# GpSimd instead of VectorE applies the causal mask in a fused attention and feed-forward layer

## The chip, the cores and the metric

The kernel runs on all 8 cores of one Trainium2 chip. Each core does the same program on its own data and there is no exchange between cores. The metric is the device time in microseconds of the slowest core. TensorE is called PE here, VectorE DVE, ScalarE ACT, GpSimd POOL, and the queue that issues the transfers SP.

## The reference, cut to what matters

```python
# x: (2, 2048, 256), 16 heads of 16 channels
def attn(x, W_attn, W_k2, W_proj):                    # x is layer-normalised
    q, k = split(x @ W_attn); v = heads(x)
    scores = einsum('bhtd,bhsd->bhts', q, k) / sqrt(16)
    attn = softmax(where(tril, scores, -1e9))         # the causal mask
    y = einsum('bhts,bhsd->bhtd', attn, v)
    e = v[:, :, 1:] - y[:, :, :-1]
    k2 = heads(x[:, :-1] @ W_k2); q2 = q[:, :, 1:]
    qa = -leaky_relu(-q2 / 4, 0.02); ka = sigmoid(0.02 * k2 / 4)
    y2 = tril(qa @ ka^T) @ e                          # shifted by one token
    return merge(y) @ W_proj + merge(y2) @ W_proj
x = x + layernorm(attn(layernorm(x)))
x = x + layernorm((silu(xn @ wg.T) * (xn @ wu.T)) @ wd.T)   # 768 hidden, weights int / 127
```

## The kernel before, in words

Each core makes 512 output rows of one of the two sequences. It works over a window of 2048 tokens that ends with its own rows. The window is taken in blocks of 512 tokens (stretches 0 to 2), and the last block, whose rows the core writes out, in two halves of 256 queries (stretches 3 and 4). A stretch has four groups `q` of four heads, so there are 20 groups: 0 to 3 for stretch 0, 4 to 7, 8 to 11, and 12 to 19 for the two halves.

A group runs over units. In stretches 0 to 2 a unit is one chunk of 128 keys against 512 queries (4, 8 and 12 units a group); in the halves a unit holds two chunks against 256 queries each (7 and 8 units). For every unit and each half of the four heads, PE makes the scores in PSUM (`scores`, L972), ACT takes the exponential into the tile `probs` in SBUF (L555, 128x1024 at full width, less where the causal corner leaves queries out), and two units later (`LAG = 2`) PE multiplies them with the values (`values`, L989). `probs` is a ring of three units (`PRING`).

Where a chunk lies on the diagonal, the 128 queries that meet their own keys have to be masked, for two heads at a time: a tile of 128 partitions by 2x128. DVE does it by taking the minimum with the constant tile `causal`, which holds 0 where the key is later than the query and the largest float elsewhere (`mask`, L760). There are four diagonal chunks in a group of stretches 0 to 2, in its last four units, and two in a group of the halves, both in its last unit: 8 and 4 mask instructions a group, 128 in all. `values` waits for the count `masked` before it reads such a unit.

Each engine's order is written out by hand. `schedule()` names the extra steps that are done after each unit (`steps_after`), and each engine does its own part of a step when its loop comes to that unit: X transposes the normalised block, S makes q and k and splits them into parts that go through DRAM, F makes the features `ka`, R finishes them (DVE takes a reciprocal, L905, POOL multiplies, L493), T transposes a group's result and divides it (DVE L751, L767 to L775), after which POOL subtracts it from the next values (L502, into `e_padded`), G and M multiply that with the features, A, Y, P, E, N, U, D, Z belong to the core's own rows. POOL's loop also converts the three feed-forward weights, each at a fixed unit (`CONVERT`, L532). On DVE the steps of a unit came first and its masks after them. At the start of each stretch DVE loads a flag and branches on it (L947, L948).

## Time and profile before

| | us |
|---|---|
| median of 3 runs (lowest, highest) | 431.29 (430.91, 432.61) |
| the profiled execution's own time | 435.24 |
| its span, first to last instruction, slowest core (core 4) | 433.3 |
| spans of the other seven cores | 425.0 to 429.1 |
| PE matmul busy | 386.0 (89%) |
| ACT busy | 303.5 (70%) |
| DVE busy | 226.3 (52%) |
| POOL busy | 60.8 (14%) |

All times of the trace are those of core 4. A busy PE is not a PE at its peak, since matmuls are pipelined and their ends are modelled. The chain that ended last is PE 65%, ACT 12%, DVE 12%, "issue" 9%. The stretches begin at about 36, 77, 149, 251 and 312 us of the trace, and after about 396 us only the tail of the own rows remains. In rows of the timeline the columns are start, duration in us, engine, line, operation, out<-in, count, and in brackets the idle time before the first of them and what ended it.

### The profile page before, as it was taken

What the parts mean: (1) busy time and instruction counts of PE and PEld (TensorE: products, weight loads), DVE (VectorE), ACT (ScalarE), POOL (GpSimd) and SP (SyncE); (2) the same over time, 40 slices, a digit from 0 to 9 for tenths busy, and PEclk for the clock granted to TensorE, in tenths of its full rate; (3) what the DMA queues carried; (4) which work ended last, traced back from release to release, by engine and by line L of the source; (5) the groups of instructions that cost most, each with busy time, mean ns of one, the idle gap of its engine ahead of it and who ended that gap; (6) DMA issues with size and microseconds to landing.
All of it is one profiled execution on the core that took longest, in us unless ns stands there. A gap on an engine that the chain in (4) does not pass through costs nothing.

```text
span 433.3 us, 8980 instructions; the slowest of 8 cores (425.0 to 433.3 us)
## 1 busy us (share of the span) xinstructions
PE 386.0 (89%) x3490; PEld 168.7 (39%) x3490; DVE 226.3 (52%) x597; ACT 303.5 (70%) x372; POOL 60.8 (14%) x74
## 2 busy tenths in 40 slices
PE   7777999798989989899998989999999997997982
PEld 2333344222325323233332234554455543545452
DVE  3566376586562496443554223323326687754645
ACT  1136467769776898778989899889886895492041
POOL 6004022220102031000410011010000012100010
PEclk9788899989999999999999999999999998999998
DMA  6678324302180002303303262420100000000000
GB/s 152 112 223 205 113 68 130 88 2 73 44 226 14 13 26 75 104 7 85 86 2 110 80 154 74 129 45 6 40 8 2 8 2 8 2 26 2 0 2 28
DMA packets 35557, 27.85 MB, mean 64 GB/s; under 512 B 10913, under 2 KB 34722, under 8 KB 35490
## 3 DMA queue, kind: packets, MB, share of 16 engines
q1 hardware_dynamic: 35506, 27.19, 23.3%
q8 instruction: 30, 0.49, 0.5%
q14 instruction: 21, 0.17, 0.2%
HBM read 16.69 MB, written 10.49 MB: 63 GB/s over the span
## 4 chain that ended last, share of the span: by engine, by line
PE 65%; ACT 12%; DVE 12%; issue 9%; DMA 2%; DVEq 0%; ACTq 0%; SPq 0%
PE o_ps L989 22%; PE s_ps L972 14%; ACT probs L555 9%; PE aux_ps L1044 8%; PE aux_ps L1052 4%; PE aux_ps L1071 4%; PE s_ps L1184 2%; PE aux_ps L1062 2%; DMA x_block<-in_x 2%; PE aux_ps L1117 2%; PE aux_ps L1126 1%; DVE e_padded L868 1%; PE aux_ps L1094 1%; DVE probs L760 1%; PE aux_ps L1099 1%
## 5 line engine op out<-in xcount | busy, mean ns | idle before, releaser
L555 ACT ACTIVATE probs<-s_ps 128x1024 f32<-128x1024 f32 (+3 forms) x312 | 272.3, 929 | 45.1 <-PE s_ps L972 43.1
L989 PE MATMUL o_ps<-probs,v_and_one 128*32 128x256 f32 (+3 forms) x1728 | 152.0, 449 | 4.0 <-DVE probs L760 2.6
L972 PE MATMUL s_ps<-q_stack,k_stack 52*128 52x256 f16 (+3 forms) x864 | 112.2, 308 | 13.6 <-ACT probs L555 12.4
L972 PEld LDWEIGHTS s_ps<-q_stack,k_stack 52*128 52x128 f16 x864 | 33.1, 93 | 137.6 <-ACT probs L555 96.8
L760 DVE TENSOR_TENSOR probs<-probs,causal 128x256 f32<-128x256 f32 x128 | 54.5, 462 | 24.9 <-ACT probs L555 24.4
L989 PEld LDWEIGHTS o_ps<-probs,v_and_one 128*32 128x32 f32 x1728 | 41.1, 109 | 46.8 <-issue 32.3
L502 POOL TENSOR_TENSOR e_padded<-v_next,y_padded 128x256 f32<-128x256 f32 (+1 forms) x20 | 12.9, 643 | 197.8 <-DVE y_padded L775 181.9
L1044 PE MATMUL aux_ps<-xn_t,w_all 128*128 128x512 f32 x64 | 36.3, 699 | 0.5 <-ACT xn_t L573 0.5
L580 ACT ACTIVATE parts_sb<-aux_ps,part_scale 128x512 f16<-128x512 f32 x16 | 11.0, 688 | 21.2 <-PE aux_ps L1044 21.2
L663 DVE SCALAR_TENSOR_TENSOR parts_sb<-aux_ps,part_scale,parts_sb 128x512 f16<-128x512 f32 x16 | 12.0, 750 | 26.4 <-ACT parts_sb L580 26.2
L905 DVE RECIPROCAL ka_exp<-ka_exp 128x256 f32<-128x256 f32 x12 | 20.3, 1725 | 4.5 <-issue 4.5
L493 POOL TENSOR_SCALAR ka_tokens<-ka_exp,valid 128x256 f32<-128x256 f32 x16 | 14.9, 934 | 49.2 <-DVE ka_exp L905 29.9
L751 DVE COPY o_t<-o_ps 128x512 f32<-128x512 f32 (+1 forms) x20 | 11.6, 578 | 15.3 <-PE o_ps L989 11.3
L1071 PE MATMUL aux_ps<-e_padded,ka_tokens 128*128 128x64 f32 x128 | 18.4, 282 | 0.0
L1044 PEld LDWEIGHTS aux_ps<-xn_t,w_all 128*128 128x128 f32 x64 | 12.4, 214 | 14.1 <-issue 12.5
L1071 PEld LDWEIGHTS aux_ps<-e_padded,ka_tokens 128*128 128x128 f32 x128 | 15.9, 191 | 3.6 <-issue 3.2
L1052 PE MATMUL aux_ps<-w_all,xn_t 128*128 128x256 f32 x64 | 17.2, 418 | 0.0
L918 DVE SCALAR_TENSOR_TENSOR local_products<-aux_ps,qa_unscale,before 128x512 f32<-128x512 f32 x16 | 12.0, 748 | 9.9 <-PE aux_ps L1085 9.6
L481 POOL TENSOR_SCALAR ka_exp<-ka_exp 128x512 f32<-128x512 f32 x6 | 9.2, 1534 | 53.4 <-ACT ka_exp L593 53.4
L1062 PE MATMUL aux_ps<-ident_f,o_t 128*128 128x128 f32 x64 | 11.2, 287 | 5.4 <-DVE o_t L751 5.4
L597 ACT CAST x1n_t_hi<-aux_ps 128x512 f16<-128x512 f32 x2 | 1.2, 582 | 20.7 <-PE aux_ps L1109 20.7
L767 DVE TENSOR_SCALAR inv_sum<-aux_ps 128x16 f32<-128x16 f32 (+1 forms) x20 | 3.4, 168 | 20.7 <-PE aux_ps L1062 20.5
(130 smaller groups left out, 335.2 us busy)
## 6 DMA issues: line engine op xcount, KB each, us to landing
parts_dram<-parts_sb SPq DMA_DIRECT2D x20, 256.0 KB, 2.2
k_stack<-parts_dram SPq DMA_DIRECT2D x16, 192.0 KB, 3.5
q_stack<-parts_dram SPq DMA_DIRECT2D x16, 192.0 KB, 3.7
parts_dram<-parts_sb SPq DMA_DIRECT2D x20, 128.0 KB, 1.9
x_block<-in_x SPq DMA_DIRECT2D x4, 512.0 KB, 7.2
xn_dram<-xn_block SPq DMA_DIRECT2D x4, 512.0 KB, 5.0
v_next<-xn_dram SPq DMA_DIRECT2D x12, 128.0 KB, 2.7
ka_stack<-parts_dram SPq DMA_DIRECT2D x4, 192.0 KB, 3.6
```

What stands on the lines that cost most here:

```text
L493: nc.gpsimd.tensor_scalar(kan[:, n % 2, i], kex[:, i], valid[:, tile:tile + 1], None, ALU.mult).then_inc(kan_ready, 1)
L502: nc.gpsimd.tensor_tensor(e[:, 0:k, :, 0:D], vnext[:, q % 2, 0:k].rearrange("p i (j d) -> p i j d", d=D), y[:, 0:k, :, 0:D], ALU.subtract) ...
L555: nc.scalar.activation(pr[:, unit % PRING, half, :, t0:t1], s_ps[:, 2 * half:2 * half + 2, t0:t1], ACT.Exp, scale=exp_scale).then_inc(prob ...
L663: last = nc.vector.scalar_tensor_tensor(hi_lo[:, s, 1], src, scale, hi_lo[:, s, 0], ALU.mult, ALU.subtract).then_inc(lo_ready, 1)
L760: nc.vector.tensor_tensor(tile, tile, causal[:].unsqueeze(1).to_broadcast([P, 2, P]), ALU.min).then_inc(masked, 1)
L905: nc.vector.reciprocal(kex[:, i], kex[:, i]).then_inc(inverse_ready, 1)
L972: last = nc.tensor.matmul(s_ps[:, 2 * half + odd, at + t0:at + LEN[q]], ks[of, pair, chunk * P:(chunk + 1) * P], qs[of, pair, OFF[q] + t0: ...
L989: last = nc.tensor.matmul(o_ps[PAD * j:PAD * (j + 1), q % 2, t0:LEN[q]], va[:, chunk, v0:v0 + PAD], pr[:, unit % PRING, j // 2, j % 2, at ...
L1044: last = nc.tensor.matmul(bank, w[:, k, c0:c0 + P], xt[:, k], start=(k == 0), stop=(k == KT - 1))
L1052: last = nc.tensor.matmul(bank[:, i * C:(i + 1) * C], xt[:, k, tok], w[:, k, 0:C], start=(k == 0), stop=(k == KT - 1))
L1062: last = nc.tensor.transpose(bank[:, i * P:(i + 1) * P], ot[:, i * P:(i + 1) * P], idf[:])
L1071: last = nc.tensor.matmul(bank[:, r * CG:(r + 1) * CG], kan[:, n % 2, c0 + c, m * P:(m + 1) * P], e[:, c, :, 0:D], start=(c == 0), stop=(c ...
```

## The change

The masks move from DVE's program to POOL's. For each diagonal tile POOL issues `affine_select` in place: it keeps the element where query minus key index is at least 0 and writes 0 elsewhere, so no constant tile is read. The tile `causal`, its transfer and its array are gone, and the waits for the constants count six transfers and not seven (96 and not 112). In POOL's loop the masks of a unit come first, ahead of the weight conversion and of all other steps of that unit. The waits of the masks (`probs_ready`) and what they signal (`masked`) stay the same.

```diff
+                def mask(q, u):
+                    unit = FIRST[q] + u
+                    for half in range(2):
+                        pool.wait_ge(probs_ready, 2 * unit + half + 1)
+                        for at, chunk in chunks_of(q, u):
+                            t0 = at + first_query(q, chunk)
+                            tile = pr[:, unit % PRING, half, :, t0:t0 + P]
+                            nc.gpsimd.affine_select(tile, tile, [[0, 2], [1, P]], ALU.is_ge, fill=no_weight, base=0, channel_multiplier=-1).then_inc(masked, 1)
...
+                no_weight = pool.to_reg(0.0)
                 for unit in range(-1, ALL + 1):
+                    q = max([p for p in range(GROUPS) if FIRST[p] <= unit], default=0)
+                    if 0 <= unit < ALL and PACK[q] * (unit - FIRST[q]) >= DIAG[q]:
+                        mask(q, unit - FIRST[q])
                     if unit in CONVERT:
...
-                def mask(q, u):
-                    unit = FIRST[q] + u
-                    for half in range(2):
-                        dve.wait_ge(probs_ready, 2 * unit + half + 1)
-                        for at, chunk in chunks_of(q, u):
-                            t0 = at + first_query(q, chunk)
-                            tile = pr[:, unit % PRING, half, :, t0:t0 + P]
-                            nc.vector.tensor_tensor(tile, tile, causal[:].unsqueeze(1).to_broadcast([P, 2, P]), ALU.min).then_inc(masked, 1)
...
                         for name, args in steps_after(FIRST[q] + u):
                             step(name, args)
-                        if PACK[q] * u >= DIAG[q]:
-                            mask(q, u)
```

POOL in stretch 0, before. `ka_tokens` and `ka_exp` are the features, `v_and_one` the values, `e_padded` the next values minus the result.

```order
L493 TENSOR_SCALAR ka_tokens<-ka_exp,valid 128x256 x4
L474 COPY v_and_one<-xn_block 128x4x16x16
L481 TENSOR_SCALAR ka_exp<-ka_exp 128x512
L502 TENSOR_TENSOR e_padded<-v_next,y_padded 128x16x16
L481 TENSOR_SCALAR ka_exp<-ka_exp 128x512
L502 TENSOR_TENSOR e_padded<-v_next,y_padded 128x16x16 x2
L493 TENSOR_SCALAR ka_tokens<-ka_exp,valid 128x256 x4
```

The same piece of POOL after the change, in which L502 is the select and the subtraction is L511.

```order
L493 TENSOR_SCALAR ka_tokens<-ka_exp,valid 128x256 x4
L502 AFFINE_SELECT probs<-probs 128x2x128 x4
L474 COPY v_and_one<-xn_block 128x4x16x16
L502 AFFINE_SELECT probs<-probs 128x2x128 x10
L481 TENSOR_SCALAR ka_exp<-ka_exp 128x512
L502 AFFINE_SELECT probs<-probs 128x2x128 x2
L511 TENSOR_TENSOR e_padded<-v_next,y_padded 128x16x16
L502 AFFINE_SELECT probs<-probs 128x2x128 x2
L481 TENSOR_SCALAR ka_exp<-ka_exp 128x512
L502 AFFINE_SELECT probs<-probs 128x2x128 x6
L511 TENSOR_TENSOR e_padded<-v_next,y_padded 128x16x16
L502 AFFINE_SELECT probs<-probs 128x2x128 x8
```

All 32 masks of stretch 0 now stand between POOL's feature and subtraction steps.

POOL at the start of the halves, before: the conversions of the weights stand between the subtractions.

```order
L502 TENSOR_TENSOR e_padded<-v_next,y_padded 128x16x16 x2
L532 CAST w_gate_sb<-w_int 128x1536
L502 TENSOR_TENSOR e_padded<-v_next,y_padded 128x8x16
L532 CAST w_up_sb<-w_int 128x1536
L502 TENSOR_TENSOR e_padded<-v_next,y_padded 128x8x16
L532 CAST w_down_sb<-w_int 128x1536
```

After:

```order
L511 TENSOR_TENSOR e_padded<-v_next,y_padded 128x16x16
L502 AFFINE_SELECT probs<-probs 128x2x128 x4
L545 CAST w_gate_sb<-w_int 128x1536
L511 TENSOR_TENSOR e_padded<-v_next,y_padded 128x8x16
L545 CAST w_up_sb<-w_int 128x1536
L502 AFFINE_SELECT probs<-probs 128x2x128 x4
L511 TENSOR_TENSOR e_padded<-v_next,y_padded 128x8x16
L545 CAST w_down_sb<-w_int 128x1536
```

Each group of the halves has four masks ahead of its conversion or subtraction, and the masks of the next group stand behind the conversion of `w_up`.

DVE at the end of stretch 0, before: the last group's masks stand among the steps and ahead of the flag's load.

```order
L781 COPY state<-aux_ps 128x64
L760 TENSOR_TENSOR probs<-probs,causal 128x2x128 x2
L751 COPY o_t<-o_ps 128x512
L760 TENSOR_TENSOR probs<-probs,causal 128x2x128 x2
L767 TENSOR_SCALAR inv_sum<-aux_ps 128x16
L769 RECIPROCAL inv_sum<-inv_sum 128x16
L775 TENSOR_TENSOR y_padded<-aux_ps,inv_sum 128x16x16
L760 TENSOR_TENSOR probs<-probs,causal 128x2x128 x2
L947 TENSOR_LOAD flag
```

After:

```order
L785 COPY state<-aux_ps 128x64
L764 COPY o_t<-o_ps 128x512
L771 TENSOR_SCALAR inv_sum<-aux_ps 128x16
L773 RECIPROCAL inv_sum<-inv_sum 128x16
L779 TENSOR_TENSOR y_padded<-aux_ps,inv_sum 128x16x16
L951 TENSOR_LOAD flag
```

DVE comes to the load of the flag directly from the division.

## Rows read from the trace of the kernel before

**Rows 1.** The page's busy us, share of the span, instructions, by engine.

```profile
PE 386.0 (89%) x3490; PEld 168.7 (39%) x3490; DVE 226.3 (52%) x597; ACT 303.5 (70%) x372; POOL 60.8 (14%) x74
```

**Rows 2.** Waits of PE by releaser: us in total, times, longest.

```profile
PE s_ps L972 <- ACT probs L555: 12.4, 35, 1.0
PE aux_ps L1062 <- DVE o_t L751: 5.4, 4, 2.8
PE o_ps L989 <- DVE probs L760: 2.6, 3, 1.3
```

**Rows 3.** Line L760 on DVE: duration in ns, least, median, most.

```profile
L760 DVE TENSOR_TENSOR probs<-probs,causal x128: 411/421/1256, 38.9 to 395.1; 128x256 f32<-128x256 f32 x128
```

**Rows 4.** POOL's groups by form: busy us, mean ns, idle before.

```profile
L493 POOL TENSOR_SCALAR ka_tokens<-ka_exp,valid 128x256 f32<-128x256 f32 x16 | 14.9, 934 | 49.2 <-DVE ka_exp L905 29.9 <-ACT ka_exp L593 19.3
L481 POOL TENSOR_SCALAR ka_exp<-ka_exp 128x512 f32<-128x512 f32 x6 | 9.2, 1534 | 53.4 <-ACT ka_exp L593 53.4
L502 POOL TENSOR_TENSOR e_padded<-v_next,y_padded 128x256 f32<-128x256 f32 x12 | 9.2, 765 | 103.5 <-DVE y_padded L775 87.6 <-DMA v_next<-xn_dram 15.9
L474 POOL COPY v_and_one<-xn_block 128x1024 f32<-128x1024 f32 x4 | 4.4, 1090 | 6.8 <-DVE xn_block L637 6.8
L511 POOL CAST ka_tokens<-w_int 128x256 f16<-128x256 f32 x6 | 2.4, 398 | 31.1 <-DVEq L874 31.1
```

**Rows 5.** Timeline, a group of stretch 2: DVE's first mask, then PE's masked values.

```profile
221.26 0.43 DVE L760 TENSOR_TENSOR probs<-probs,causal 128x256 f32<-128x256 f32 x1 [1.74 <-ACT probs L555]
...
223.12 1.06 PE L989 MATMUL o_ps<-probs,v_and_one 128*32 128x512 f32 x8
...
224.44 0.85 PE L989 MATMUL o_ps<-probs,v_and_one 128*32 128x384 f32 x8
...
225.69 0.64 PE L989 MATMUL o_ps<-probs,v_and_one 128*32 128x256 f32 x8
...
227.49 0.42 PE L989 MATMUL o_ps<-probs,v_and_one 128*32 128x128 f32 x8
```

**Rows 6.** Timeline of PE in stretch 0: first values of groups 2 and 3.

```profile
66.96 1.06 PE L989 MATMUL o_ps<-probs,v_and_one 128*32 128x512 f32 x8
...
74.00 1.07 PE L989 MATMUL o_ps<-probs,v_and_one 128*32 128x512 f32 x8
```

**Rows 7.** Timeline in the halves: exponential of half 0, then masked values, groups 12, 19.

```profile
261.82 1.02 ACT L555 ACTIVATE probs<-s_ps 128x1024 f32<-128x1024 f32 x1
...
265.42 0.86 PE L989 MATMUL o_ps<-probs,v_and_one 128*32 128x256 f32 x16 [0.51 <-DVE probs L760]
...
391.94 1.03 ACT L555 ACTIVATE probs<-s_ps 128x1024 f32<-128x1024 f32 x1 [1.19 <-PE s_ps L972]
...
395.71 0.86 PE L989 MATMUL o_ps<-probs,v_and_one 128*32 128x256 f32 x16 [1.28 <-DVE probs L760]
```

**Rows 8.** Timeline at the start of stretch 1, DVE and PE.

```profile
77.75 1.28 DVE L760 TENSOR_TENSOR probs<-probs,causal 128x256 f32<-128x256 f32 x2
...
82.76 3.37 DVE L905 RECIPROCAL ka_exp<-ka_exp 128x256 f32<-128x256 f32 x2 [3.73 <-issue]
...
86.12 0.68 DVE L751 COPY o_t<-o_ps 128x512 f32<-128x512 f32 x1
...
86.94 0.63 PE L1062 MATMUL aux_ps<-ident_f,o_t 128*128 128x128 f32 x4 [2.81 <-DVE o_t L751]
```

**Rows 9.** By stretch: length; busy PE, PEld, DVE, ACT, POOL; granted PE clock; DMA.

```profile
87.00:90.00 3.00, 3.00 (x18) 0.71 (x18) 3.00 (x3) 1.13 (x2) 1.07 (x2) 0.72 0.00 0
90.00:93.00 3.00, 3.00 (x20) 1.15 (x18) 2.00 (x6) 2.35 (x3) 1.62 (x2) 0.71 0.00 0
```

**Rows 10.** Timeline: POOL's conversion of `w_up`, SP's issue of its transfer; the landing time.

```profile
260.06 0.37 SPq L454 DMA_DIRECT2D w_int<-in_w_up  x1
...
270.06 1.46 POOL L532 CAST w_up_sb<-w_int 128x1536 f16<-128x1536 int32 x1
...
w_int<-in_w_up SPq DMA_DIRECT2D x1, 768.0 KB, 4.4
```

More of the change, by code:

```diff
@@ L209, in layer @@
         idf, idb = sb("ident_f", [P, P], F32), sb("ident_b", [P, P], BF16)
[L210 removed]
+        later_t = sb("later_keys_t", [P, P], BF16)
         before, own = sb("before", [P, P], F32), sb("own_head", [P, 2, CG], F32)
@@ L411, in _ @@
                     sp.dma_start(qs[base:base + EXTRA, :, :], t["q_rows"]).then_inc(rows_in, 16)
-                for dst, name in ((causal, "causal"), (idb, "ident_bf"), (idh, "ident_h"), (later_t, "later_t"), (before, "before"), (own, "own"), (valid, "valid")):
+                for dst, name in ((idb, "ident_bf"), (idh, "ident_h"), (later_t, "later_t"), (before, "before"), (own, "own"), (valid, "valid")):
                     sp.dma_start(dst[:], t[name]).then_inc(consts_in, 16)
@@ L484, in valid_features @@
                     if n == 0:
-                        pool.wait_ge(consts_in, 112)
+                        pool.wait_ge(consts_in, 96)
                         step_read(pool, "F", n, i // 2)
@@ L941, in _ @@
                     step(name, args)
-                dve.wait_ge(consts_in, 112)
+                dve.wait_ge(consts_in, 96)
                 for q in range(GROUPS):
@@ L1143, in _ @@
                 pe.wait_ge(rows_in, 64)
-                pe.wait_ge(consts_in, 112)
+                pe.wait_ge(consts_in, 96)
                 pe.wait_ge(pads, 6)
@@ L1231 @@
         "heads": np.repeat(np.eye(HPM, dtype=np.float32), D, axis=0),
-        "causal": np.where(i[:, None] > i[None, :], 0.0, np.finfo(np.float32).max).astype(np.float32),
         "later_t": np.where(i[:, None] < i[None, :], NEG, 0.0).astype(bf16),
```

1 line of the change is left out of this document (removed).

## The prediction

> **What bounds the kernel now.** I read the busy times first. PE's matmuls fill 89% of the span, DVE's work 52% of it, and POOL's only 14% [rows 1]. Neither DVE nor POOL is the bound by its sum, so the change pays or costs only through waits on PE's queue. The list of PE's waits came next: 12.4 us for ACT's exponentials in 35 short waits, 5.4 us for DVE's copy of a group's result in 4 waits, and 2.6 us for DVE's masks in 3 waits [rows 2]. So all that masks on DVE cost directly is 2.6 us, and what they cost by holding DVE up is some part of the 5.4 us. The gain is small from the start. The loss has no such ceiling: PE's values stand in its queue in front of the next scores, ACT lives on those scores, and a mask that comes late stops PE and then ACT. So the question is whether POOL finishes each mask before PE reaches the values, and for that I read the timeline around three kinds of masks [rows 5 to 7].
>
> **What a select on POOL costs.** The trace has none, so its price d (128 partitions by 256 floats, in place) is bounded by neighbours [rows 4]. Lower end: POOL's cast of 128x256, one tensor in and out and no arithmetic, 0.398 us. Middle: the subtraction with two tensors in, 0.765 us, and the multiplication by a column, one float tensor in and one out, 0.934 us. Upper end: the addition on 128x512 at 1.534 us; a select that makes its index in one pass and chooses in a second would cost about that. I take 0.934 us: one float input, one float output and an operation on each element is what a select does, and that row is nearest to it in form. DVE's price for the same tile was 0.421 us [rows 3].
>
> The Trainium skill speaks for a lower price: "GPSIMD Engine Reference", section 4.1, has one-input operations on GpSimd at roughly line rate. The cast of 0.398 us agrees with it, the multiplication of 0.934 us does not. By that rule the select would be near the cast and the time would be the one of the first rival below.
>
> **Stretches 1 and 2: eight groups, eight masks each.** In the group shown, the first masked tile is ready when DVE starts on it, at 221.26. PE begins the four masked values at 223.12, 224.44, 225.69 and 227.49 [rows 5]. The count before the third is 6 masks in 4.43 us, before the fourth 8 masks in 6.23 us. A hand-over from DVE to PE takes 0.14 us (copy ends 86.80, PE starts 86.94 [rows 8]). With POOL going from one mask to the next, 6 x 0.934 + 0.14 = 5.74, which is 1.3 us late; 8 x 0.934 + 0.14 = 7.61, 1.4 us late. Eight groups at 1.35: 10.8 us. In two of them, one in each stretch, POOL also copies values for 1.09 us in the middle of the masks [rows 4], 2.2 us more. Together 13.0 us.
>
> **Stretch 0: four groups, all units masked.** Groups 2 and 3 begin 7.04 us apart (66.96 and 74.00 [rows 6]). In that time POOL would do 8 masks and a subtraction: 8 x 0.934 + 0.765 = 8.24, so 1.2 us late a group. Group 1 has more room on PE but also two additions of 1.534 us on POOL, group 0 has PE's long S steps as cover. Three groups at 1.2: 3.6 us. POOL is here the full bound: it is busy from one mask to the next.
>
> **The halves: eight groups, four masks each, all in one unit.** The first tile is ready when ACT has done half 0: 262.84 and 392.97. PE starts the values at 265.42 and 395.71 [rows 7]. That is 2.58 and 2.74 us, in which DVE was late too, since a step of the own rows stood ahead of its masks. POOL needs 4 x 0.934 and about 0.24 for two hand-overs, 3.98 us: 1.4 and 1.2 us late. Eight groups at 1.3: 10.4 us.
>
> **What is given back.** DVE loses its 128 masks. At the start of stretch 1 its two last masks (77.75 to 79.03) stand ahead of the flag's load, the idle 3.73 us behind it and the reciprocals, at whose end PE has waited 2.81 us for the copy [rows 8]. Without masks that chain starts 1.2 us earlier. Behind that wait PE ran its next 6 us at a granted clock of 0.72 and 0.71 [rows 9], a mean between the levels of 1.2 and 2.4 GHz, which costs 6 x 0.28 = 1.7 us; a shorter wait may keep the clock, I count half, 0.8. A mask wait in stretch 1 of 0.8 us (the rest of 2.6 after the 0.51 and 1.28 of [rows 2, 7]) goes too. Together 2.8 us. The 0.51 and 1.28 are not counted again, as the budgets run to the starts that include them. Then PE's waits for ACT, 12.4 us, can swallow some lateness, as ACT catches up while PE stands: I count somewhat less than half of them, 5 us, a choice and no measurement.
>
> **What I cost at nothing.** The missing transfer and the count of 96: nothing waits for the constants where work is due. The weights: the conversion of `w_gate` now comes after group 12's masks, about 262.9 + 3.7 = 266.7 and not 258.6, and so the transfer of `w_up` is issued near 268.3 and not at 260.06. It lands 4.4 us later [rows 10], about 273, its conversion of 1.46 us ends near 275, and group 13's masks are ready to start at about 278. So 3 us of cover remain; were the transfer 3 us slower, group 13's masks would be late by the excess. The subtraction in stretch 0 waits behind two masks at most, 1.9 us, and its product is made two units later, so this is inside the lateness above.
>
> **The sum.** 13.0 + 3.6 + 10.4 = 27.0 late, less 2.8 and 5: 19 us more. Against the profiled execution's own time that is 435.24 + 19 = 454 us; that execution was 3.95 us above the median of the runs, so for the median 431.29 + 19 = 450 us.
>
> The same sum for other prices d. At 0.78: stretches 1 and 2 late by 0.4 a group and one copy's worth, 5; stretch 0 nothing; the halves 8 x 0.7 = 5.6; less 2.8 and 5, so 434. At 1.15: 8 x 2.8 + 2.2, and 3 x 2.9, and 8 x 2.2, so 51 - 8 = 43, 474 us. The steep part starts near d = 0.72, where 6 d + 0.14 meets 4.43.
>
> **Rivals.** (1) The select is as fast as a copy, d of 0.40 to 0.65. Then eight masks take at most 5.3 us of the 6.23, no values are late, and the relief of DVE remains: 2.8 us, and from the halves most of 0.51 and 1.28, so about 4 us less, 427.5. For it speaks the cast's row, against it the multiplication's [rows 4], which has the same data and takes more than twice as long. (2) The price is on the edge, 0.65 to 0.78: lateness in the halves of some tenths a group, about 8 x 0.35 = 2.8, equals the relief of 2.8, and the time stays at 431. (3) The select makes two passes, d about 1.5: 8 x (8 x 1.5 + 0.14 - 6.23) + 2 = 49, stretch 0: 3 x 5.7 = 17, the halves 8 x 3.6 = 29, less 8: 431 + 87 = 518. Waits of 3 to 6 us would then also pull the clock down as in [rows 9]. It speaks for it that a select needs an index which no neighbour makes; against it, that the multiplication already takes more than twice the cast for one operation and leaves room.
>
> **How the numbers follow.** The forecast, slower by 4 to 45 us with d between 0.78 and 1.2, has 0.42; its own range is 434 to 476. Rival 3 and what lies between has 0.15. Rival 1 has 0.28, rival 2 0.15, most of it within the band. What a measurement of this kernel can tell from no change is about 0.5%, 2.2 us. So faster 0.30, same 0.13, slower 0.57. The likeliest time is 450. The range goes down to 427, the middle of rival 1, and up to 482, above the forecast's end and into rival 3, and leaves a little under 0.2 outside.
>
> **What would show it.** The select's duration on POOL decides all: above 0.72 us PE must show waits at its values for POOL, about 1.3 us in each group of stretch 2, in the unit two behind the first masked one and the next, and as much once in each group of the halves; POOL's busy time must be near 60.8 + 128 x 0.934 = 180 us. If the select is under 0.65 us and PE still waits for it, a hand-over or the order is to blame and not the price. DVE's reciprocals of stretch 1 should start 1.2 us earlier relative to the stretch's start. PE waiting for `w_up` by way of group 13's masks would show the conversion's step wrong. I am wrong in kind if masks come in time everywhere.

## The result: 1.1% faster where 4% slower was forecast

The changed kernel took 427.57 us (median of four runs, 427.25 to 449.46) beside 431.88 us of the kernel before on the same chip (430.91 to 432.61). The ratio is 0.989, with a 95% interval of 0.986 to 0.993. Forecast was 450 us, so the sign was wrong; the time lies at the lower end of the range of 427 to 482. Two further series gave ratios of 0.992 (0.989 to 0.995) and 0.990 (0.985 to 0.994). Some runs of most series, like the one of 449.46 us, fell in a slower state in which the cores of a die show a lower granted clock: the medians here are of all runs, the ratios and intervals of the others alone.

The page of the changed kernel (slowest core, span 425.3 us, execution 427.25 us): busy us, share of the span and instructions by engine, then the select's group and that of PE's values (busy, mean ns | idle before and its releaser).

```profile
PE 383.6 (90%) x3490; PEld 168.2 (40%) x3490; DVE 174.5 (41%) x469; ACT 303.2 (71%) x372; POOL 109.5 (26%) x202
...
L991 PE MATMUL o_ps<-probs,v_and_one 128*32 128x256 f32 (+3 forms) x1728 | 151.5, 448 | 2.0 <-POOL probs L502 2.0
...
L502 POOL TENSOR_SCALAR_AFFINE_SELECT probs<-probs 128x256 f32<-128x256 f32 x128 | 50.4, 407 | 111.4 <-ACT probs L568 110.7
```

Against [rows 1], POOL has 48.7 us more and DVE 51.8 less, and PE's own work is nearly the same. A select takes 407 ns, a little less than DVE's 421 [rows 3] and like POOL's cast of 398 [rows 4]. Its neighbours on POOL have hardly changed (multiplication 928 ns). PE's values wait only 2.0 us for POOL.

PE's waits in the changed kernel, slowest core (us in total, times, longest), which answer to [rows 2]:

```profile
PE s_ps L974 <- ACT probs L568: 14.0, 38, 1.0
PE aux_ps L1064 <- DVE o_t L764: 2.7, 3, 1.1
PE o_ps L991 <- POOL probs L502: 2.0, 2, 1.1
```

The waits for masks are 2.0 where they were 2.6, those for ACT 14.0 where they were 12.4. What went is the longest wait for `o_t`, 2.8 us: 5.4 in 4 became 2.7 in 3. So I compared the starts of PE's matmuls one by one, counted from the first scores, as medians over the cores. The profiled execution of the changed kernel is 1.0 us ahead 10 us before the transposes of stretch 1 that had this wait, 4.2 ahead at them, 5.5 ahead 5 us later, and 4.7 at the end. Most of the gain is made at that place. Here is the same place in the changed kernel (timeline of DVE, core 4; start, length; in brackets the idle time before and its releaser), which answers to [rows 8]:

```profile
71.95 0.42 DVE L779 TENSOR_TENSOR y_padded<-aux_ps,inv_sum 128x256 f32<-128x256 f32 x1
73.14 3.36 DVE L909 RECIPROCAL ka_exp<-ka_exp 128x256 f32<-128x256 f32 x2 [0.76 <-issue]
```

In [rows 8] the reciprocals began 3.73 us after the last mask, and the releaser was "issue": nothing that the profile shows. Here it is 0.76 us. And behind it (windows of 3 us, core 4; length; busy PE, PEld, DVE, ACT, POOL; granted PE clock; DMA), where [rows 9] had a clock of 0.72 and 0.71:

```profile
76.00:79.00 3.00, 3.00 (x28) 0.96 (x20) 3.00 (x5) 2.71 (x4) 1.00 (x2) 1.00 0.07 25
79.00:82.00 3.00, 2.89 (x24) 0.54 (x22) 2.15 (x4) 3.00 (x4) 2.31 (x3) 1.00 0.00 0
```

So three things stand together in the trace: an idle time of DVE behind its branch, 3 us longer or shorter, PE's wait of 2.8 us for the copy behind it, and a fall of the clock. My prediction had taken the first as fixed. What are several us behind a branch, and why did they go? The branch is the `dve.If(slow > 0)` at each stretch's start; it jumps over `maxima`, which never runs with this data. I measured, on all 8 cores, the time from the branch's end to the next instruction of DVE. It was 4.7 us in stretch 1, 0.5 in stretch 2, 4.2 in stretch 3 before; 0.5, 3.1 and 3.7 after. (The last masks of stretch 0 are still running on DVE for the first 0.9 of the 4.7 us and are not counted as the next instruction. Stretch 0 has such a branch too, but DVE waits for its inputs behind it in any case.) Taking 128 mask instructions out of DVE's program had moved every later instruction forward in it, by 32 places at the branch of stretch 1 and by 64 at that of stretch 2. That gave a first theory: the time is set by where in DVE's program the jump lands.

### The profile page after: what moved, and what is told of

It is laid out like the page before. It is cut to its first block, busy times and chain, and to the rows that moved or that the text cites. A ratio compares the mean times of both kernels' runs of the same rounds, so it can differ in the third digit from the quotient of the medians.

```text
span 425.3 us, 8980 instructions; the slowest of 8 cores (418.8 to 425.3 us)
## 1 busy us (share of the span) xinstructions
PE 383.6 (90%) x3490; PEld 168.2 (40%) x3490; DVE 174.5 (41%) x469; ACT 303.2 (71%) x372; POOL 109.5 (26%) x202
## 4 chain that ended last, share of the span: by engine, by line
PE 67%; ACT 14%; issue 8%; DVE 8%; POOL 1%; ACTq 0%; DVEq 0%; POOLq 0%
PE o_ps L991 22%; PE s_ps L974 14%; ACT probs L568 11%; PE aux_ps L1046 8%; PE aux_ps L1054 4%; PE aux_ps L1073 4%; PE s_ps L1135 2%; PE s_ps L1186 2%; PE aux_ps L1064 2%; PE aux_ps L1119 2%; PE aux_ps L1128 1%; DVE y_padded L872 1%; DVE e_padded L872 1%; PE aux_ps L1096 1%; PE aux_ps L1101 1%
## 5 line engine op out<-in xcount | busy, mean ns | idle before, releaser
L502 POOL TENSOR_SCALAR_AFFINE_SELECT probs<-probs 128x256 f32<-128x256 f32 x128 | 50.4, 407 | 111.4 <-ACT probs L568 110.7
L511 POOL TENSOR_TENSOR e_padded<-v_next,y_padded 128x256 f32<-128x256 f32 (+1 forms) x20 | 12.4, 620 | 94.9 <-DVE y_padded L779 85.8
L1046 PE MATMUL aux_ps<-xn_t,w_all 128*128 128x512 f32 x64 | 33.2, 646 | 0.7 <-ACT xn_t L586 0.7
L1054 PE MATMUL aux_ps<-w_all,xn_t 128*128 128x256 f32 x64 | 18.2, 436 | 0.0
L1046 PEld LDWEIGHTS aux_ps<-xn_t,w_all 128*128 128x128 f32 x64 | 11.3, 197 | 13.1 <-issue 10.6
L1054 PEld LDWEIGHTS aux_ps<-w_all,xn_t 128*128 128x128 f32 x64 | 13.4, 219 | 3.5 <-issue 1.3
```

Of the source, the lines that this page charges most:

```text
L502: nc.gpsimd.affine_select(tile, tile, [[0, 2], [1, P]], ALU.is_ge, fill=no_weight, base=0, channel_multiplier=-1).then_inc(masked, 1)
L511: nc.gpsimd.tensor_tensor(e[:, 0:k, :, 0:D], vnext[:, q % 2, 0:k].rearrange("p i (j d) -> p i j d", d=D), y[:, 0:k, :, 0:D], ALU.subtract) ...
L1046: last = nc.tensor.matmul(bank, w[:, k, c0:c0 + P], xt[:, k], start=(k == 0), stop=(k == KT - 1))
L1054: last = nc.tensor.matmul(bank[:, i * C:(i + 1) * C], xt[:, k, tok], w[:, k, 0:C], start=(k == 0), stop=(k == KT - 1))
```

## Experiments

Positions are indices in DVE's instruction list. "Gap" is the time from the branch's end to DVE's next instruction, median of 8 cores. A "pad" is `nc.vector.memset(spare[:, i:i + 1], 0.0)` of one element, 59 ns by itself. Ratios are to the kernel before of the same series (its medians: 431.2 for e1 to e4, 431.8 for e5 to e8, 431.5 for e9 to e12, 431.7 for e13 to e16, 433.3 for e17 and e18), 95% intervals in brackets.

**e1: the changed kernel with 32 pads** ahead of DVE's loop over groups, so that stretch 1 lands where it did before.

```
+                for i in range(32):
+                    nc.vector.memset(spare[:, i:i + 1], 0.0)
                 for name, args in steps_after(-1):
...
                 for q in range(GROUPS):
```

> The changed kernel with 32 one-element memsets added on DVE right at the start, where DVE waits about 6 us for the input block. They put DVE's later instructions back by as many places as the 32 masks of stretch 0 took, so that the jump at the start of stretch 1 starts and lands at the same places of DVE's program as in the kernel before, with no mask on DVE. Theory A (the wait behind the jump hangs on where in the program it lands): DVE again waits about 4.6 us between the branch and the first reciprocal (0.5 us in the changed kernel), PE again waits for the copy before T of group 3, 1.5 to 2.8 us, with the fall of the clock behind it, and the time is 2.5 to 4 us above the changed kernel, 430 to 431.5. Theory B (the wait is short because DVE has less work): nothing changes, the wait stays at 0.5 us and the time at 427.5.

Measured: 431.58 us, ratio 0.999 (0.996 to 1.003). The gain is gone, with the masks still on POOL. Gaps 4.9, 2.9 and 0.5 us: the first is back. The timeline of DVE, core 4:

```profile
78.79 3.37 DVE L910 RECIPROCAL ka_exp<-ka_exp 128x256 f32<-128x256 f32 x2 [5.19 <-issue]
```

**e2: the kernel before with 96 pads** at the same place.

> The kernel before, masks on DVE, with 96 one-element memsets on DVE at the start. Theory A: 96 is chosen so that the jump at the start of stretch 1 lands as far behind a multiple of 128 instructions as in the changed kernel (47), and the ones of stretches 2 and 3 where long waits were seen (121, 82). So the wait behind the first branch falls from 4.6 to about 0.5 us and PE's wait of 2.8 us with the fall of the clock goes (3 to 4 us gained), while the one in stretch 2 rises from 0.5 to 3 or 4 us and may give 1 to 3 us back: time 428 to 431. Theory B: nothing changes, all waits stay, 432.

Measured: 431.96 us, 1.002 (0.999 to 1.005), a miss at first sight. But PE was 4.2 us ahead behind stretch 1 (gap 0.8) and lost that at stretch 2, whose gap had become 3.9. The pads had moved the second branch too.

**e3: the kernel before, DVE's masks ahead of its other steps** (the two lines of `mask(q, u)` above the loop over steps).

> The kernel before, masks still on DVE, but ahead of DVE's other steps of the unit, as POOL does them in the changed kernel. It tells the order apart from the engine. If the order is what helped: PE's waits for masks (2.6 us in 3, and two of 0.5 us in stretch 0 that are put down to ACT) go, 1 to 3 us gained. The rival: DVE's steps get later by the masks, PE's waits for DVE's copies and divisions grow, and the time is the same or up to 3 us longer. I expect 430 to 434, no clear change, since the wait behind the branch stays.

Measured: 432.22 us, 1.002 (0.999 to 1.005). The order on DVE alone brings nothing that can be measured.

**e4: the changed kernel with every select made twice**, the second behind a wait for the first.

```
-  nc.gpsimd.affine_select(tile, ...).then_inc(masked, 1)
+  nc.gpsimd.affine_select(tile, ...).then_inc(once, 1)
+  selects.append(1)
+  pool.wait_ge(once, len(selects))
+  nc.gpsimd.affine_select(tile, ...).then_inc(masked, 1)
```

> The changed kernel with each select done twice, the second after the first has signalled, so that a mask costs POOL about 2 x 0.407 + 0.1 = 0.9 us. It tests the sum of the prediction apart from the price that it took. By that sum with d = 0.9: eight groups 1.1 us late each and 2.2 for the two copies, 2.7 in stretch 0, 9.4 in the halves, 23 us in all, less 5 for what ACT's waits swallow: 445 us (442 to 451). PE shows waits for POOL before its values in every group. If the slack was read wrongly from the timeline, the time stays below 435.

Measured: 450.77 us, 1.044 (1.037 to 1.050), 23.2 us above the changed kernel. PE's waits, slowest core:

```profile
PE o_ps L996 <- POOL probs L507: 18.6, 23, 2.1
PE s_ps L979 <- ACT probs L573: 10.6, 27, 0.9
```

With a dearer mask PE waits for POOL in 23 places where it waited in 2. The price was the step that failed. Two selects and the hand-over between them take 0.84 us from one mask to the next (mean on core 5), less than the 0.9 expected here and the 0.934 of the prediction; that the time comes out at the 450 us of the forecast all the same is luck, and taken apart further down.

**e5: the kernel before with 96 pads at the start and 32 at the start of group 6.** It mends what e2 lost at stretch 2.

> The kernel before, masks on DVE, with 96 one-element memsets on DVE at the start and 32 more at the start of group 6, in stretch 1, where DVE waits for ACT. The jump of stretch 1 then lands 47 instructions behind a multiple of 128 and that of stretch 2 lands 25 behind one, both places where only 0.5 us passed behind the branch. Theory A (the whole gain of the changed kernel came from where the jump lands): both waits are 0.5 us, PE's waits behind them go, and the time is 427 to 428.5, as fast as the changed kernel with the masks still on DVE. Rival (the move of the masks is worth 1.5 us or more by itself): 429 to 431. If the 96 alone decided: 432, as with 96.

Measured: 429.0 us, 0.992 (0.989 to 0.996), gaps 0.8, 0.5 and 3.8. The masks are on DVE as before, 128 more instructions run on it, and most of the gain is there.

**e6: the changed kernel with 70 pads in a row at the start of group 6**, to shorten the gap of stretch 2.

> The changed kernel with 70 one-element memsets on DVE at the start of group 6, so that the jump of stretch 2 lands 31 instructions behind a multiple of 128 and no longer 89. Theory A: the 2.9 us behind that branch become 0.5. What it is worth is read from PE's waits there, which are at most 1.1 us in the changed kernel: 0 to 1 us gained, 426.5 to 427.5. If the place of landing doesn't matter the 2.9 us stay.

Measured: 429.54 us, 0.994 (0.991 to 0.998), gaps 0.5, 0.5 and 3.6. The gap went, and nothing was gained. It isn't the pads: in a row they start every 21 ns, so that all 70 take 1.45 us, and beside e12, the changed kernel itself, PE's matmuls start within 0.5 us of each other all along. Beside the first profile of the changed kernel PE loses 2.5 us in stretch 1, and there the clock falls, at 118 to 122 us on five cores. e12 has the same loss at the same place without a pad; what it is comes below.

**e7: the changed kernel, POOL's masks behind its other steps of the unit** (the `mask` call moved below the loop over steps).

> The changed kernel with POOL's masks behind its other steps of the unit and not ahead of them; DVE's program is the same, so its jumps land in the same places. With selects of 0.407 us POOL has slack, so I expect no difference (427 to 428.5). The rival: a mask then waits behind POOL's waits for DVE's divisions or for the weights' transfer, as the subtraction in front of group 5's masks does now, and PE waits for POOL at several places: 429 to 434.

Measured: 433.41 us, 1.002 (0.999 to 1.006). PE's waits, slowest core:

```profile
PE o_ps L991 <- POOL probs L502: 3.9, 5, 1.1
...
PE o_ps L991 <- ACT probs L568: 1.9, 2, 1.1
```

The second I take for late masks too, put down to ACT whose event came with them. The gaps are those of the changed kernel; behind its other steps POOL is late in stretch 0 and the gain is lost. "In front" is needed for it to cost nothing.

**e8: the changed kernel without the masks' work.** POOL waits and raises `masked`, so the probabilities above the diagonal stay unmasked: a ceiling for any way to mask.

```
-  nc.gpsimd.affine_select(tile, ...).then_inc(masked, 1)
+  pool.sem_inc(masked, 1)
```

> The changed kernel with no masks: POOL only waits and signals, so later keys are not left out of the result. It is the ceiling of what any engine could gain on the masks, with DVE's jumps where the changed kernel has them. PE's waits for POOL, 1.9 to 2.2 us on the cores, go; 425.5 to 427. If less than 1 us is gained, POOL's selects are hidden as good as wholly.

Measured: 423.22 us, 0.981 (0.975 to 0.986). All 128 masks together still cost some 4 us; e17 below gets half of them back with every mask in place.

By now the theory "where it lands" fitted all gaps: short for landings 25 to 50 past a multiple of 128, long for 18 and for 79 to 121. But all jumps were 213 instructions long, so place of branch, place of landing and blocks could not be told apart. The next kernels put pads **into** the bodies that are jumped over. They never run.

**e9: the changed kernel with 0, 0, 64, 77 pads in the bodies of the four stretches; e10: the kernel before with 0, 96, 32, 45.**

```
     with dve.If(slow > 0):
         maxima(n)
+        for i in range((0, 96, 32, 45)[n]):
+            nc.vector.memset(spare[:, i:i + 1], 0.0)
```

> The changed kernel, with one-element memsets written into the body of DVE's rarely taken branch: 64 in that of stretch 2 and 77 in that of stretch 3. They are jumped over, so none runs; they only shift where the jumps land, to 559, 921 and 1311 instructions (47, 25 and 31 past a multiple of 128) instead of 559, 857 and 1170 (47, 89 and 18). Theory (the time behind a jump is set by where it lands): DVE's gap behind its branch falls from 2.9 to about 0.5 us in stretch 2 and from 3.7 to about 0.5 in stretch 3; in stretch 2 TensorE waits less, so the time is 0.5 to 2.5 us below that of the changed kernel of the same call, about 426; stretch 3's gap was hidden and brings nothing. Rival A (the executed memsets of the earlier runs moved the time by their own 59 ns each and not by the landing): nothing moves, 427.6, and the gaps stay. Rival B (a longer jump costs more, whatever it lands on): gaps of 3 us or more in stretches 2 and 3.

> The kernel before (masks on DVE), with 96, 32 and 45 memsets inside the jumped-over bodies of stretches 1, 2 and 3: the jumps land at 687, 1049 and 1439 (47, 25 and 31 past a multiple of 128, as in the changed kernel with such memsets), before 79, 25 and 114. No instruction more is executed. Theory (landing): the gap of 4.6 us behind the branch of stretch 1 becomes 0.5, and the time falls by 4 to 5 us to 427 to 428 with the masks where they were. What is left between this kernel and the changed one with the same landings is what the move of the masks is worth by itself: 0 to 1.5 us. Rival (the gain of the changed kernel came from the masks leaving DVE): this one stays at 431.5, and the other is 4 to 5 us faster.

(e9's edit is the same with its own numbers.) Measured: e9 428.49 us, 0.994 (0.991 to 0.997), gaps 0.5, 2.9 and 3.5. e10 435.15 us, 1.009 (1.005 to 1.013), gaps 4.6, 3.7 and 3.8. Both missed: the landings were the "short" ones (47, 25, 31 past a multiple of 128) and the gaps stayed or became long. My theory of the landing fell. In e10 the wait for the copy grew, in PE's waits of its slowest core:

```profile
PE aux_ps L1065 <- DVE o_t L752: 9.2, 6, 4.1
```

e10 is the kernel before, with not one executed instruction changed, and it is 3.7 us slower: with the masks on DVE, a long gap in stretch 2 costs time too.

All 42 gaps of the 14 profiles so far (three in each, up to e12; many are the same placement again) fell in line under another rule. Cut DVE's program into blocks of 128 instructions that begin between 62 and 68 past a multiple of 128. Where a jump lands in the block behind its own, the gap is 0.5 to 0.8 us. Where it lands two blocks further, it is 2.9 us or more (2.7 on the shortest single core).

**e11: e9, and POOL's subtraction (`next_minus_y`) of groups below 12 one unit later**, behind that unit's masks.

> The changed kernel with the memsets in the bodies of stretches 2 and 3, and GpSimd's subtraction of groups below 12 issued one unit later, behind the masks of that unit and ahead of its other steps. In the trace of the changed kernel that subtraction waits up to 16 us for VectorE, with a group's first masks queued behind it, and TensorE waits 1.1 us for them at two places. Theory: these waits (2.0 us in 2) go, and it is 0.5 to 2 us faster than the same kernel without this edit, 424 to 425.5. Rival (the subtraction's sum is needed by TensorE three units on, and its delay is passed to the step G and the banks behind it): no gain, or up to 2 us slower.

Measured: 428.87 us, 0.994 (0.991 to 0.997), beside e9's 428.49. The wait that it aimed at went (of PE's two waits for POOL one of 0.8 us is left on core 4), and the time did not move. Its profile has a new wait of 0.87 us in stretch 0, at the product that uses the subtraction, and behind it the clock falls on five cores, at 64 to 70 us.

**e12: the changed kernel again**, beside e9 to e11.

> The changed kernel again, beside the three runs above on the same chip: 427.6 (ratio 0.989 to 0.993), to compare with them without a change of call. Theory (landing): it lies within 1.5 us of the kernel before whose jumps have the same first landing, and 0.5 to 2.5 us above the one with memsets in the bodies of stretches 2 and 3. Rival (masks): it is 4 us below the kernel before with memsets.

Measured: 427.85 us, 0.992 (0.989 to 0.995).

**e13: the changed kernel, five of 16 turns left out of the jumped-over body of stretch 2; e14: the kernel before, three and seven turns left out of those of stretches 1 and 2.** On other data, where `maxima` runs, these two would not be complete.

```
                 def maxima(n):
-                    for j in range(H):
+                    for j in range(H - (0, 3, 7, 0)[n]):
```

(This is e14's edit; e13's has `(0, 0, 5, 0)`.)

> The changed kernel with five of the 16 turns of the jumped-over body of stretch 2 left out on VectorE (for the data here that body isn't run, but the kernel is not complete without them): VectorE's branch stays at instruction 644, the jump is 148 long instead of 213. All 42 gaps behind a branch seen so far fall apart by one rule: cut VectorE's program into blocks of 128 instructions that begin some 64 past a multiple of 128; where the jump lands in the block behind the branch's own, the gap is 0.5 to 0.8 us, where it lands one block further, 2.9 to 4.9 us. Theory (blocks): here it lands in the next block, and the gap of stretch 2 falls from 2.9 to 0.5 us; time 1 to 2.5 us below the changed kernel of the same call. Rival (the place of the branch alone decides, 4 past a multiple of 128): the gap stays 2.9 us and the time stays. Stretch 3 stays long and hidden in both.

> The kernel before, masks on VectorE, with 3 and 7 turns left out of the jumped-over bodies of stretches 1 and 2 on VectorE: the jumps are 174 and 122 long and land in the next block in both; no executed instruction is added, removed or moved. Theory (blocks): gaps of 0.5 us in stretch 1 (4.6 before) and in stretch 2 (0.5 before); the time falls by 4 to 5 us, to 427 to 427.5, and what is left to e13_after_short_body, 0 to 3 us, is what the masks' move is worth when neither kernel has a long gap that TensorE feels. Rival 1 (the place of the branch alone): stretch 1 stays at 3.9 to 4.7 us and stretch 2 becomes long too; the time is 433 to 435, as with the memsets in the bodies. Rival 2 (the gain is the masks' own, the gaps only go with it): gaps short, time still 431.

Measured: e13 428.11 us, 0.991 (0.988 to 0.994), gaps 0.5, 0.5 and 3.3. e14 427.05 us, **0.988 (0.984 to 0.992)**, gaps 0.8, 0.5 and 4.0. The branch of e13 stood at the same place as in the changed kernel (644), only its jump was 148 long and not 213, and its gap fell from 2.9 to 0.5: the place of the branch alone doesn't decide, the blocks do. In e14, PE's waits (core 4) have lost the long one of 2.8 us, and the masks' are those of [rows 2]:

```profile
PE aux_ps L1062 <- DVE o_t L751: 2.6, 3, 1.1
PE o_ps L989 <- DVE probs L760: 2.6, 3, 1.3
```

Its DVE, at the place of [rows 8], goes on without a pause where it stood idle for 3.73 us, and the clock stays at 1.00 (timeline and window of core 4):

```profile
72.56 1.28 DVE L760 TENSOR_TENSOR probs<-probs,causal 128x256 f32<-128x256 f32 x2
73.76 3.35 DVE L905 RECIPROCAL ka_exp<-ka_exp 128x256 f32<-128x256 f32 x2
```

```profile
77.00:80.00 3.00, 3.00 (x28) 1.12 (x28) 3.00 (x5) 2.71 (x4) 1.39 (x2) 1.00 0.00 1
```

**e15: the changed kernel, complete, with 10 pads at its start and 20 behind the last unit of each of groups 4, 5 and 6**, an attempt at a better version.

> The changed kernel, complete, with 10 executed one-element memsets on VectorE at its start and 20 behind the last unit of each of groups 4, 5 and 6 (0.6 us and three times 1.2 us of VectorE, at places where it then waits 2 to 3 us for TensorE). The branches stand at 355, 713 and 1026: stretches 1 and 2 jump into the next block, stretch 3 does not (hidden). Theory (blocks): gaps 0.5 us in both, and a time 0.5 to 2.5 us below the changed kernel of the same call if the memsets cost nothing. Rival (the memsets delay TensorE, as 70 in a row did): gap short, but no gain or 1 us slower.

Measured: 427.47 us, 0.988 (0.984 to 0.992), gaps 0.5, 0.5 and 3.5.

**e16: the changed kernel a third time**, beside e13 to e15.

> The changed kernel beside the three: 427.6, ratio 0.989 to 0.992 to the kernel before. By the theory of blocks it lies 1 to 2.5 us above e13_after_short_body, and within 1.5 us of e14_before_short_bodies.

Measured: 427.91 us, 0.990 (0.985 to 0.994). So e13 and e15 are no better within the intervals: the gap of 3 us that the changed kernel still has in stretch 2 costs nothing that can be measured.

The place of branch and landing, with the gaps that tell the theories apart (blocks counted from 64):

```
kernel, stretch          branch  length  landing mod 128  blocks on   gap us
before, 1                  378     213          79            2          4.7
before, 2                  708     213          25            1          0.5
changed, 1                 346     213          47            1          0.5
changed, 2                 644     213          89            2          3.1
changed, 3                 957     213          18            2          3.7
e10, 1                     378     309          47            2          4.6
e9, 2                      644     277          25            2          2.9
e13, 2                     644     148          24            1          0.5
e14, 1                     378     174          40            1          0.8
e14, 2                     669     122          23            1          0.5
```

All 54 gaps of these 18 profiles follow the rule on every core, and so do the six of e17 and e18; they stand at 28 different placements in all. The twelve of e13 to e16 came after the rule was written down. With blocks of 64, 96, 160, 192 or 256 instructions no place of the borders divides the short gaps from the long ones.

That left e14 at 427.05 and the changed kernel at 427.91: is the masks' move worth nothing? The granted clock of single cores says more. A run takes what its slowest core takes, so I listed, core by core, where PE's clock falls below full speed and what it costs (3-us windows, their length times the missing share):

```
profile            cores with a fall at     cores with a fall at    spans of cores with
                   79 to 90 us, cost        118 to 130 us, cost     no fall from 46 to 410 us
before             7 of 8, 1.7 to 3.4       none                    none
changed            none                     2 of 8, 3.4             418.8 to 422.2
changed (e12)      none                     6 of 8, 3.2 to 3.4      420.3, 421.6
changed (e16)      none                     5 of 8, 3.4 to 5.1      418.4
e13                none                     3 of 8, 3.3 to 3.4      418.5 to 419.7
e14                none                     none                    421.3 to 424.2
e8, no masks       none                     none                    419.7 to 421.1
```

The first fall stands behind PE's wait for the copy [rows 8, 9]. The second is new, and in front of it stands the longest of PE's new waits. In the changed kernel, core 0 (timeline of POOL and PE; then windows of PE alone: length, busy, granted clock, DMA):

```profile
118.53 0.72 POOL L511 TENSOR_TENSOR e_padded<-v_next,y_padded 128x256 f32<-128x256 f32 x1 [15.86 <-DVE y_padded L779]
...
120.12 1.06 PE L991 MATMUL o_ps<-probs,v_and_one 128*32 128x512 f32 x8 [1.13 <-POOL probs L502]
```

```profile
121.00:124.00 3.00, 3.00 (x24) 0.61 0.14 31
124.00:127.00 3.00, 3.00 (x23) 0.50 0.00 0
127.00:130.00 3.00, 3.00 (x14) 0.75 0.02 5
```

POOL comes to the subtraction of group 5 and waits there for DVE; the first masks of the next group stand behind it.

**e17: the changed kernel, with POOL's subtraction of group 5 alone one unit later; e18: two units later.**

```
                         mask(q, unit - FIRST[q])
+                    for args in late:
+                        next_minus_y(*args)
+                    late = []
...
+                        elif name == "T" and args[0] in (5,):
+                            late.append(args)
                         elif name == "T":
                             next_minus_y(*args)
```

> The changed kernel with POOL's subtraction of group 5 alone issued one unit later, behind that unit's two masks. In the three profiles of the changed kernel that subtraction waits 15.9 us for DVE until about 118 us, the first masks of the next group stand behind it, PE waits 1.12 us for them, and right behind that the granted clock is 0.50 to 0.55 for 5 us or more on 2 to 6 of the 8 cores, which costs 3.4 us; on no core of the kernel before or of e14 does the clock fall there. A core with that fall is the slowest in most of these profiles. Theory (the masks' move saves some 2 to 3 us on a core without a fall, and its own 1.1 us wait gives them back by the clock on the slowest core): the wait shrinks to 0.3 us or less, no core falls at 118 to 130 us, and the time is 1 to 3 us below the changed kernel, 425 to 426.5, ratio about 0.986. Rival (the fall comes by chance and not by the wait; or another fall, near 355 us, then makes the slowest core): falls stay, or the time stays at 427.5.

> The same with the subtraction of group 5 two units later, behind four masks. Theory: PE's wait for masks goes altogether, but PE's product of it stands right behind the first values of the group (121.3 us), so PE may wait for the subtraction instead, up to 1 us; with a wait that long the fall of the clock stays on some cores, and the time is 426 to 428. Rival (only a wait for masks matters): as e17 or better, 425 to 426.

Measured: e17 425.46 us, **0.983 (0.977 to 0.990)**; e18 425.44 us, 0.981 (0.976 to 0.987). In both no core has a fall at 118 to 130 us, and in e17's profile all eight spans lie between 419.4 and 421.4 us. In e17 no wait of PE for POOL or for the subtraction is left there, in e18 one of 0.42 us ahead of the product that uses the subtraction, which costs nothing that can be measured. The window of e17, core 0, that answers to the one with 0.61 above:

```profile
121.00:124.00 3.00, 3.00 (x24) 1.00 0.02 5
```

Both leave nothing out and are faster than the kernel before. The changed kernel was not run beside them, so against it the comparison goes by way of the kernel before: its ratios were 0.989 to 0.992, and these are some 0.8% lower, about what the intervals can tell (most of them overlap). That the fall is gone on all 16 cores of two profiles, where it stood on 2, 6 and 5 of 8, speaks for the gain more than the medians do. So moving the masks to POOL is worth something, it seems, once PE no longer waits for them in stretch 1.

## Why the prediction was wrong, step by step

**The price of a select** was the step that decided. I took 0.934 us, from the multiplication by a column, between bounds of 0.398 and 1.534 [rows 4]; it is 0.407, at the lower bound. The argument "one float input, one float output and an operation on each element is what a select does" chose the neighbour by its form, and the cast has one input and one output too. I had cited the Trainium skill, "GPSIMD Engine Reference", section 4.1, where one-input operations run at about line rate; the trace agrees for the select with 0.407 us, and by it the time would have been rival 1's. I had given that 0.28.

**Stretches 1 and 2 (13.0), stretch 0 (3.6), the halves (10.4).** None of it came. At 0.407 POOL ends eight masks in well under the 6.23 us of [rows 5], as the same sum says. In a group of stretch 2 of the changed kernel (core 4), POOL waits for ACT between masks and PE's values follow without a wait (rows between are left out):

```profile
215.63 1.25 POOL L502 TENSOR_SCALAR_AFFINE_SELECT probs<-probs 128x256 f32<-128x256 f32 x3 [0.41 <-ACT probs L568]
...
216.21 0.64 PE L991 MATMUL o_ps<-probs,v_and_one 128*32 128x256 f32 x8
...
218.01 0.43 PE L991 MATMUL o_ps<-probs,v_and_one 128*32 128x128 f32 x8
```

The sum of lateness itself was sound, and e4 shows it. At the 0.84 us that a mask cost there, the prediction's own terms give 7.7 us for stretches 1 and 2, 1.3 for stretch 0 and 7.5 for the halves, 16.5 in all. Between the slowest cores of the two profiles (446.0 and 425.3 us) PE's waits for POOL rose by 16.6 us.

What follows such waits was not sound. Waits for ACT fell by 3.4 us, where I had allowed 5: the right sign and nearly the size. The falls of the clock cost 10.2 us and not 3.4, a term that I had counted only for rival 3. Together that is 20.0 of the 20.7 us. So e4 meets the 450 us of the forecast by luck: its masks are cheaper than 0.934 us, and the clock makes up for it.

**Given back, 2.8 us.** The mask wait and the earlier chain are real but small. The clock that I had half counted (0.8) came back in full. What I missed stands in a row that I had quoted: 3.73 us of idle time put down to "issue" [rows 8]. I left it as it was, a part of a chain that only starts 1.2 us earlier. From the end of the division to DVE's reciprocals it was 4.9 us before and is 0.8 us now: 4.2 us earlier and not 1.2. It is the cost of a jump that lands two blocks on, and it depends on how many instructions stand ahead of it. It held the 2.81 us of PE's wait and the fall of the clock.

**Rival 1** named the time, 427.5, nearly to the tenth, and not the reason. It counted on the relief of DVE and on the masks' waits. e14 has the masks on DVE as before, with the same executed instructions, and takes 427.05 us beside 427.91 of the changed kernel. So as it was made, the move of the masks is worth nothing that can be measured, and the gain is the short gap of stretch 1; e5 says the same less cleanly, and e1 from the other side.

What is the relief, then? An estimate from the clock and the starts on all cores: from the first scores to PE's last values, less what the falls of the clock in between cost, the mean of eight cores is 350.3, 350.3 and 350.4 us in the three profiles of the changed kernel, 351.8 in e14 and in e5, 354.5 in the kernel before and 349.1 in e17. Single cores of one profile differ by up to 4 us, so a tenth means nothing here. The relief is some 1.5 us, less than half of the 4 us that rival 1 gave it, and the move's own new wait gives it back through the clock on the slowest core. e17, which only takes this wait away, is about 2 us faster.

**Cost at nothing.** The transfer and the count of constants: right. The weights (core 4): POOL waited 0.42 us for the transfer of `w_up` and PE not at all, so the cover held:

```profile
255.63 0.37 SPq L454 DMA_DIRECT2D w_int<-in_w_up  x1
...
261.05 1.46 POOL L545 CAST w_up_sb<-w_int 128x1536 f16<-128x1536 int32 x1 [0.42 <-DMA w_int<-in_w_up]
```

The subtraction I had put at nothing in stretch 0 alone, where it "waits behind two masks at most". I had not asked what waits behind **it**. In stretch 1 its wait for DVE's `y` is 15.9 us long and has a group's first masks behind it: PE's wait of 1.13 us, and with the clock 3.4 us more. That is a second step that failed, hidden in the time by the gain of the gap, and e17 shows its price, about 2 us.

**The tests that I had named.** POOL's busy time of 180 us: 109.5, which said at once that the price was wrong. Waits of 1.3 us in each group: two waits in all on the slowest core, of 1.1 and 0.8 us. I called it "wrong in kind if masks come in time everywhere": so it was.

## What to carry to other kernels

An idle time put down to "issue" behind a taken branch is not a constant: when a change adds or removes instructions ahead of it, some microseconds may come or go, and a control that only pads or cuts the code that is jumped over tells that from the edit itself. When work moves to an engine that waits in order, ask for each of that engine's own long waits what will now stand behind it: here 1.1 us of waiting on PE brought a fall of the clock that cost three times as much. Where an operation has no row, take neighbours by what they read and write, and give both ends of their range a real chance.

## What the runs showed of the chip that I had not expected

**The time behind a taken branch on DVE** is 0.5 to 0.8 us or 2.9 to 4.9 us (medians of 8 cores), by whether the jump (122 to 309 instructions) lands in the next block of 128 or two on. I think that it is the fetch of instructions. The page of the profile of the changed kernel has a queue of instruction transfers (packets, MB, share):

```profile
q14 instruction: 21, 0.17, 0.2%
```

The large ones of these packets have 8,192 bytes. In the kernel before (core 4) the branch of stretch 1 ended at 78.1 us and such packets started at 80.8 and 83.6; at the branch of stretch 2 (151.1) one had started at 144.4, 7 us ahead, and the next at 152.6. In the long case a packet must come first, and DVE goes on soon after it. The packets do not name their engine, so this part is argued from times and not shown.

The Trainium skill has the rule in "Runtime: NRT & Kernel Launch", section "Instruction fetch mechanics": fetching is sequential, and a taken branch to a target outside a window of two pages must wait for a transfer. The gaps agree with a window of the current and the next block. As to the size they do not: the section has blocks of 256 instructions, and with these no jump of 213 could leave the window, but a gap of 4.7 us stood behind one. Here the measured 128 decide.

**Behind a wait of PE of 1.1 us the clock can fall and cost 3.4 us more, on some cores and not on others.** In the changed kernel all cores have that wait, and the clock falls behind it on two, five and six of eight in three profiles. Why it falls on one core and not on its neighbour is open: on e13's core 2 the same wait (1.12 us) had a clock of 1.00 behind it, on its core 3 of 0.50 (timeline of core 2; then timeline and window of PE on core 3).

```profile
116.38 1.06 PE L991 MATMUL o_ps<-probs,v_and_one 128*32 128x512 f32 x8 [1.12 <-POOL probs L502]
```

```profile
121.08 1.06 PE L991 MATMUL o_ps<-probs,v_and_one 128*32 128x512 f32 x8 [1.12 <-POOL probs L502]
```

```profile
123.00:126.00 3.00, 3.00 (x19) 0.50 0.00 0
```

The slowest of eight cores then sets the time, which is why e13, with five cores between 418.5 and 422.9 us, is not faster than e16. A fall at 352 to 366 us comes and goes over the cores of most kernels alike, behind a wait of 1.57 us for DVE's `w_int`, and is what is left to remove.
